# Second batch's O projection in three 16-bit products, with the chunk order around it changed

## The edit

The second batch's attention output is no longer kept in f32: ScalarE writes its high f16 part, VectorE makes the low part from PSUM, right after its first feed-forward chunk. Pool splits O's weights into two f16 parts early. The projection of the second batch is then high x high, high x low and low x high, six matmuls for each tile instead of two in f32. The fourth gate/up chunk now comes ahead of the projection, and three down chunks instead of two come ahead of `transpose_second(1, t)`. The first batch's projection stays in f32.

```diff
--- before.py
+++ after.py
@@ -97,7 +97,9 @@
         o_t = per_batch(sb, "o_t", [P, QUADS, N], F32)
         rsum = [[sb(f"rsum{b}_{t}", [P, H], F32) for t in range(NT)] for b in range(NB)]
         o_n = [[sb(f"o_n{b}_{t}", [P, H, HD], F32) for t in range(NT)] for b in range(NB)]
-        ot = per_batch(sb, "ot", [P, DK, N], F32)
+        ot = sb("ot", [P, DK, N], F32)
+        ot_h, ot_l = (sb(n, [P, DK, N], F16) for n in ("ot_h", "ot_l"))
+        wo_h, wo_l = (sb(n, [P, DK, D], F16) for n in ("wo_h", "wo_l"))
 
         stats = [sb(f"stats{n}", [P, NT, 6], F32) for n in range(2 * NB)]
         mean_var = [sb(f"mean_var{n}", [P, NT, 2], F32) for n in range(2 * NB)]
@@ -183,7 +185,8 @@
         pair_scored, pair_exp = sem("pair_scored"), sem("pair_exp")
         pv_ready, pv_copied, last_pv_copied = sem("pv_ready"), sem("pv_copied"), sem("last_pv_copied")
         back_ready, recip_done, normed = sem("back_ready"), sem("recip_done"), sem("normed")
-        ot_ready, ot_copied = sem("ot_ready"), sem("ot_copied")
+        ot_ready, ot_copied, ot_low = sem("ot_ready"), sem("ot_copied"), sem("ot_low")
+        wo_high, wo_split = sem("wo_high"), sem("wo_split")
         wo_ready, bo_added, res_done = sem("wo_ready"), sem("bo_added"), sem("res_done")
         squares_done, largest_found, flags_made, flags_counted, flag_set = (sem(n) for n in (
             "squares_done", "largest_found", "flags_made", "flags_counted", "flag_set"))
@@ -287,6 +290,13 @@
 
                 nc.gpsimd.tensor_tensor(lo[1][:], second_f[:, n], hi[1][:], ALU.subtract).then_inc(done, 1)
 
+            def split_wo():
+
+                pool.wait_ge(w_loaded["o"], 16)
+                nc.gpsimd.tensor_copy(wo_h[:], w_f["o"][:]).then_inc(wo_high, 1)
+                pool.wait_ge(wo_high, 1)
+                nc.gpsimd.tensor_tensor(wo_l[:], w_f["o"][:], wo_h[:], ALU.subtract).then_inc(wo_split, 1)
+
             def add_bo(b):
 
                 pool.wait_ge(xn_done, b + 1)
@@ -332,6 +342,7 @@
             for padded in neg_max:
                 nc.gpsimd.memset(padded[:], 0.0).then_inc(pads_ready, 1)
             rstd_of(1)
+            split_wo()
             pool.wait_ge(k_hi, DK + 1)
             second_low(0, k_l, k_h, k_lo)
             pool.wait_ge(q_stacked[0], 16 * 3)
@@ -467,6 +478,9 @@
                 dve.wait_ge(recip_done, n + 1)
                 nc.vector.tensor_tensor(o_n[b][t][:], heads[:, :, 0:HD],
                                         rsum[b][t][:].unsqueeze(2).to_broadcast([P, H, HD]), ALU.mult).then_inc(normed, 1)
+
+            def second_ot_low(t):
+                tile_low(ot_h, ot_l, 1, t, ot_copied, ot_low)
 
             def xt_low_second(b, t):
                 tile_low(xt_h[b], xt_l[b], b, t, xt2_hi, xt2_lo)
@@ -547,6 +561,9 @@
                 divide(1, t)
             for f in range(EARLY):
                 hidden(0, f)
+                if f == 0:
+                    for t in range(NT):
+                        second_ot_low(t)
             residual_and_stats(1)
             for f in range(EARLY, FT):
                 hidden(0, f)
@@ -631,8 +648,8 @@
                 nc.scalar.activation(hi[:, :, P * t:P * (t + 1)],
                                      way_out(b, t).rearrange("p (k q) -> p k q", k=DK), ACT.Copy).then_inc(done, 1)
 
-            def copy_ot(b, t):
-                tile_high(ot[b], b, t, ot_ready, ot_copied)
+            def ot_high(t):
+                tile_high(ot_h, 1, t, ot_ready, ot_copied)
 
             def xt_high_second(b, t):
                 tile_high(xt_h[b], b, t, xt2_ready, xt2_hi)
@@ -674,7 +691,7 @@
             for s in range(END):
                 if s == OUT_STEP + 1:
                     act.wait_ge(ot_ready, NT)
-                    nc.scalar.activation(ot[0][:].rearrange("p k t -> p (k t)"), bank(FIRST_OUT_BANK),
+                    nc.scalar.activation(ot[:].rearrange("p k t -> p (k t)"), bank(FIRST_OUT_BANK),
                                          ACT.Copy).then_inc(ot_copied, NT)
                 behind = s in (LAG, LAG + 1, STEPS)
                 if 0 < s < STEPS and not behind:
@@ -697,7 +714,7 @@
             nc.scalar.activation(table_out[:], eps[:], ACT.Silu)
             gate_silu(0, 0)
             for t in range(NT):
-                copy_ot(1, t)
+                ot_high(t)
             for f in range(FT):
                 if f > 0:
                     gate_silu(0, f)
@@ -903,12 +920,19 @@
 
             def project_o(b, t):
                 pe.wait_ge(ot_copied, NT * b + t + 1)
-                pe.wait_ge(w_loaded["o"], 16)
-                if b == 0 and t > 0:
-                    pe.wait_ge(reduced_max, 2 * STEPS)
-                for k in range(DK):
-                    last = nc.tensor.matmul(way_out(b, t), ot[b][:, k, P * t:P * (t + 1)], w_f["o"][:, k, :],
-                                            start=(k == 0), stop=(k == DK - 1))
+                if b == 0:
+                    pe.wait_ge(w_loaded["o"], 16)
+                    if t > 0:
+                        pe.wait_ge(reduced_max, 2 * STEPS)
+                    terms = [(ot, w_f["o"])]
+                else:
+                    pe.wait_ge(wo_split, 1)
+                    pe.wait_ge(ot_low, t + 1)
+                    terms = [(ot_h, wo_h), (ot_h, wo_l), (ot_l, wo_h)]
+                for m, (v, w) in enumerate(terms):
+                    for k in range(DK):
+                        last = nc.tensor.matmul(way_out(b, t), v[:, k, P * t:P * (t + 1)], w[:, k, :],
+                                                start=(m + k == 0), stop=(m == len(terms) - 1 and k == DK - 1))
                 last.then_inc(wo_ready, 1)
 
             def count_flags():
@@ -985,14 +1009,15 @@
                 for t in range(NT):
                     transpose_o(1, t)
                 gate_up(0, 2, split)
+                gate_up(0, 3, split)
                 for t in range(NT):
                     project_o(1, t)
-                for f in range(3, FT):
+                for f in range(4, FT):
                     gate_up(0, f, split)
-                down(0, range(NT), range(2), split)
+                down(0, range(NT), range(3), split)
                 for t in range(NT):
                     transpose_second(1, t)
-                down(0, range(NT), range(2, FT - 2), split)
+                down(0, range(NT), range(3, FT - 2), split)
                 gate_up(1, 0, split)
                 gate_up(1, 1, split)
                 down(0, range(NT), (FT - 2, FT - 1), split)
```

## The program it belongs to

```python
def _L0_xattn_ref(tokens, context, Wq, Wk, Wv, Wo, bo):     # 16 heads of 16
    Q, K, V = (_split_heads(t) for t in (tokens @ Wq, context @ Wk, context @ Wv))
    attn = jax.nn.softmax(jnp.einsum('bhnd,bhmd->bhnm', Q, K) * SCALE, axis=-1)
    out = jnp.einsum('bhnm,bhmd->bhnd', attn, V)
    out = out.transpose(0, 2, 1, 3).reshape(b, n, h * d)
    return out @ Wo + bo
...
x = x + _L0_xattn_ref(_layernorm(x), ctx_768, Wq, Wk, Wv, Wo, bo)   # x: (16, 256, 256) f32
x = x + _L0_ffn_ref(_layernorm(x), w_gate, w_up, w_down)            # silu(x wg') * (x wu') wd', 768 hidden
```

## The kernel as it stood

| what | us |
|---|---|
| median of 3 runs | 75.48 (75.31 to 75.75) |
| the profiled execution | 75.45 |
| its span, slowest core | 73.6 (cores: 72.2 to 73.6) |
| PE busy | 64.9 (88%) |
| VectorE busy | 49.3 (67%) |
| ScalarE busy | 41.2 (56%) |
| Pool busy | 31.4 (43%) |
| O projection (line 910), share of the chain that ended last | 5% |

### Profiler output for the unedited kernel

One profiled execution on the slowest core, in us unless ns is written; L12 is line 12 of the kernel. 1 busy time (PEld: TensorE's weight loads), 2 busy tenths in 40 slices (PEclk: granted clock), 3 DMA queues, 4 the chain that ended last, 5 costly groups with the idle time before them and its releaser, 6 DMA issues.

```text
span 73.6 us, 1557 instructions; the slowest of 8 cores (72.2 to 73.6 us)
## 1 busy us (share of the span) xinstructions
PE 64.9 (88%) x579; PEld 43.1 (59%) x579; DVE 49.3 (67%) x113; ACT 41.2 (56%) x82; POOL 31.4 (43%) x42
## 2 busy tenths in 40 slices
PE   1997398999999599999999899999999999999910
PEld 1996364764654243334545365546888897988600
DVE  4506616539586849889899999815849792596730
ACT  0530035267275788887777988939192664375300
POOL 5942510306445009999999980300037427000000
PEclk9999999999999999999999999999999999999999
DMA  0996984533597800699700000000000000031031
GB/s 0 133 287 172 299 185 121 171 99 103 177 98 141 255 14 0 64 154 121 102 0 4 0 0 9 0 0 0 0 9 0 0 0 0 0 107 36 0 108 52
DMA packets 5944, 5.56 MB, mean 76 GB/s; under 512 B 560, under 2 KB 5168, under 8 KB 5936
## 3 DMA queue, kind: packets, MB, share of 16 engines
q1 hardware_dynamic: 3600, 3.28, 16.0%
q0 software_dynamic: 1328, 1.18, 13.0%
q10 hardware_dynamic: 1008, 0.98, 5.5%
HBM read 4.52 MB, written 0.52 MB: 69 GB/s over the span
## 4 chain that ended last, share of the span: by engine, by line
PE 67%; DVE 13%; DMA 7%; ACT 5%; issue 3%; POOL 1%; ACTq 0%; DVEq 0%
PE banks L940 14%; PE banks L869 10%; PE banks L792 9%; DMA x<-in_x 7%; DVE neg_max L434 5%; PE banks L910 5%; PE banks L954 5%; PE banks L737 4%; PE banks L806 4%; PE banks L750 3%; PE banks L827 2%; PE banks L772 2%; PE banks L809 2%; PE banks L755 2%; PE banks L900 1%
## 5 line engine op out<-in xcount | busy, mean ns | idle before, releaser
L434 DVE TENSOR_REDUCE neg_max<-banks 128x2 f16<-128x512 f32 x32 | 20.6, 690 | 4.6 <-PE banks L792 4.6
L621 ACT ACTIVATE probs<-banks 128x1024 f32<-128x1024 f32 x16 | 16.2, 1020 | 1.4 <-PE banks L827 1.4
L792 PE MATMUL banks<-k_stack,q_stack 64*128 64x256 f16 x64 | 10.3, 274 | 0.6 <-DVE neg_max L434 0.4
L827 PE MATMUL banks<-q_aug,k_stack 64*128 64x256 f16 x64 | 9.8, 274 | 0.0
L940 PE MATMUL banks<-xt_l,w 128*128 128x256 f16 x48 | 9.2, 273 | 0.1
L940 PE MATMUL banks<-xt_h,w 128*128 128x256 f16 x48 | 9.2, 272 | 0.1
L615 ACT ACTIVATE q_aug<-banks 128x256 f16<-128x256 f32 x16 | 6.1, 383 | 5.0 <-PE banks L809 4.8
L869 PE MATMUL banks<-probs,v_pad 128*32 128x256 f32 x128 | 8.9, 386 | 0.0
L792 PEld LDWEIGHTS banks<-k_stack,q_stack 64*128 64x128 f16 x64 | 3.4, 94 | 8.0 <-DVE neg_max L434 6.1
L366 POOL TENSOR_TENSOR probs<-probs 128x256 f16<-128x256 f32 x6 | 3.9, 670 | 9.4 <-ACT probs L650 9.4
L646 ACT ACTIVATE probs<-banks 128x256 f32<-128x256 f32 x12 | 4.6, 383 | 5.4 <-PE banks L940 4.4
(11 more groups left out here) (88 smaller groups left out, 110.6 us busy)
## 6 DMA issues: line engine op xcount, KB each, us to landing
x<-in_x SPq DMA_DIRECT2D x2, 256.0 KB, 5.9
w<-in_wg POOLq DMA_DIRECT2D x1, 384.0 KB, 6.8
w<-in_wu POOLq DMA_DIRECT2D x1, 384.0 KB, 6.8
w<-in_wd POOLq DMA_DIRECT2D x1, 384.0 KB, 8.4
out<-x SPq DMA_DIRECT2D x3, 128.0 KB, 1.7
ctx_f<-in_ctx_t ACTq DMA_DIRECT2D x2, 128.0 KB, 6.2
wq_f<-in_wq SPq DMA_DIRECT2D x1, 256.0 KB, 6.3
wv_f<-in_wv SPq DMA_DIRECT2D x1, 256.0 KB, 10.0
```

Of the source, the lines that this page charges most:

```text
L434: nc.vector.tensor_reduce(neg_max[s % NEG_MAXES][:, :, HALF * e], bank(MAX_BANK[e]).rearrange("q (h k) -> q h k", h=NT), AXX, ALU.max, neg ...
L621: nc.scalar.activation(probs[b][:, p].rearrange("k e j q -> k e (j q)"), banks[:, first:first + 2, :], ACT.Exp).then_inc(pair_exp, 1)
L792: last = nc.tensor.matmul(bank(MAX_BANK[e])[:, N * h:N * (h + 1)], q_stack[b][half(e), column(b, p), P * h:P * (h + 1)], k_stack[b][half(e ...
L827: last = nc.tensor.matmul(bank(SCORE_BANK[s % 2] + e)[:, N * k:N * (k + 1)], k_stack[b][half(e), column(b, p), P * k:P * (k + 1)], q_aug[s ...
```

## Expected

The prediction took the second batch's chain from residual to low parts as the bound: 0.65 us later start, less 0.25 given back, moves the end 0.4 us; the 0.42 saved on TensorE becomes idle. Forecast 75.85 us, range 75.2 to 76.25.

## Timing with the edit

The kernel now needs 1.8% more time.

The changed kernel takes 76.92 us (median of 4 runs, 76.53 to 77.41); the kernel before took 75.55 us beside it (4 runs, 75.31 to 75.75). The ratio is 1.0185, 95% interval 1.0134 to 1.0236, so the change costs about 1.4 us. The forecast was 75.85 us with a range up to 76.25.

The account below looks back on a forecast made before the run.

Parts of the forecast that it names:

- TensorE saves 0.42 us, 1.73 down to 1.31: Second batch's O projection: twelve f16 matmuls at 1.31 us replace eight f32 passes at 1.73; alone this would give 75.06 us.
- The chunk moved ahead of the projection delays the second batch's chain by 0.65 us: Residual-to-low-parts chain: one more 0.87 us chunk ahead, first projected tile 0.87 to 0.65; start moves from 55.28 to 55.93 us.
- slack of 0.05 to 0.1 us: Second batch's low parts: VectorE ends them at 61.03 us, TensorE needs them at 61.13 us, after its high-part matmuls.
- The 0.25 us that it gave back for slack and better hand-overs: Second batch's chain: allowance against the 0.65 us delay, leaving the low parts about 0.4 us late, at 61.5 us.
- Pool's split is free, VectorE's low parts fit: Pool idles 2.59 us where the split takes 0.60 and 1.15; VectorE's two low parts, 0.38 each, precede the third chunk.
- The end moves by what TensorE's work moves: After the low parts TensorE's work is the same, unbroken until 67.6 us, so the end moves by 0.4 us.

## Looking back

### Why the kernel is slower, and why the prediction was wrong

**The main cause** is that TensorE's program is 8 instructions longer, which moves a transfer of its code onto the output stores; it is not what the instructions compute. Adding 8 such instructions to the kernel before, in its warm-up and for the same work, gave 76.95 us, a ratio of 1.0216; taking 8 out of the changed kernel's warm-up gave 75.44 us, a ratio of 1.0009. Between the last VectorE result and the release by the landed stores the four kernels show 2.40 us (before), 3.47 (after), 3.57 (before with 8 more) and 2.39 (after with 8 fewer). Two kernels more, the 16-bit products with the chunks in the old order and the new order alone in f32, have as many TensorE instructions as the kernel before (1158 matmuls and weight loads, against 1166 in the two long ones) and show 2.51 and 2.53 us.

**The mechanism, as the packet records show it.** Code arrives in instruction packets, and those of 16,384 bytes move with TensorE's instructions, so I take them for TensorE's. Those that matter, on core 5 of before and after and on the slowest core of the two shifted kernels (us):

| kernel | packet | next packet | last store issued | last store packet ends |
|---|---|---|---|---|
| before | 70.35 to 71.26 | 73.33 | 70.65 | 72.33 |
| after | 68.50 to 69.40 | 71.50 to 73.26 | 70.44 | 73.74 |
| before, 8 more | 67.94 to 68.86 | 71.09 to 72.77 | 70.49 | 73.79 |
| after, 8 fewer | 70.41 to 71.52 | 73.68 | 70.64 | 72.58 |

The program holds a second variant of the feed-forward, in f32, which is not executed here; at its end TensorE branches over it. Before, the first of these packets starts only after that branch has begun, together with the release of the last matmuls (69.4 us), and the branch lasts from 69.44 to 72.70 us; the packet behind it comes at 73.33 us, when the stores have landed. After, the first packet came while TensorE was still working, the branch is over at 70.86 us, and the next packet starts at 71.50 us, on top of the stores. A faster branch earned nothing, as nothing waited for it, and moved a transfer into the only stretch where the DMA engines set the end. Whether the first packet starts ahead of the branch or behind it, and that the second follows the end of the branch, held on all cores of all six profiles: ahead in the two slow kernels, behind in the four others. In the two slow ones the last eight or nine packets of the last store start only when the second code packet has ended (within 0.1 us), on all 16 cores; in the four others all store packets have ended before the second code packet starts. That the second packet is set off by the end of the branch is my reading of these times.

The Trainium skill (Runtime: NRT & Kernel Launch, section Instruction fetch mechanics) says that instructions are refilled in 16 KiB blocks of 256, over a DMA queue that the sequencer drives. The packet size agrees with that; no run here shows how many instructions a packet holds. The same section calls the cost of crossing a block "mostly hidden". For TensorE's own work the traces agree: with the packet at 67.94 us in the middle of its last matmuls the feed-forward stretch took 17.28 us, against 17.27. For the kernel they do not: the block behind it held up the stores, and that cost 1.07 us.

**What the changed work did** in the feed-forward was close to the forecast. Taken step by step:

- *TensorE saves 0.42 us, 1.73 down to 1.31.* Right: the twelve 16-bit matmuls took 1.31 us, and with the old order of chunks the feed-forward stretch (from the third gate/up chunk to the last VectorE result) fell from 17.27 to 16.86 us. That kernel took 74.57 us, a ratio of 0.9888 (0.9842 to 0.9935); this is more than the 0.42 us, as its closing steps, from SyncE's release to the end of the span, were 0.37 us shorter too.
- *The chunk moved ahead of the projection delays the second batch's chain by 0.65 us, which with little slack makes the low parts 0.4 us late, and the end as well.* Right in mechanism and result: the residual started 0.66 us later in its stretch, the low parts ended 0.43 us later in it, and the stretch grew by 0.45 us. The order alone, in f32, cost 0.74 us (18.01 us) and a ratio of 1.0088. One term was wrong: the chain had no slack of 0.05 to 0.1 us. TensorE already waited 0.12 us for the low parts in the kernel before, for its low-part matmuls started at 61.09 us, 0.34 us behind the high-part ones at 60.75 us, which take 0.22. The prediction had set a start from the chain of waits, 60.91 us, against VectorE's end from the timeline, 61.03 us, and the same start is 60.75 us in the timeline. The 0.25 us that it gave back for slack and better hand-overs came out near the truth because the chain from the residual to the low parts got 0.23 us shorter (5.52 us against 5.75); no row had been given for that, so the size of this step was in part luck. The change held a gain and threw it away: the chunk that was to cover the wait for the low parts had 0.12 us to cover and made TensorE's waits, at the transposes and at the high and low parts, 0.97 us in all.
- *Pool's split is free, VectorE's low parts fit.* Right: with both in place and the old order, the stretch was 0.41 us shorter, and from the first score matmul to the first gate/up matmul all kernels with Pool's split took the same 34.4 to 34.5 us as the kernel before.
- *The end moves by what TensorE's work moves.* This is the step that failed. The sentence that what follows the low parts "is the same work in both kernels ... so the end moves by 0.4 us" took the stretch behind the last result as a constant. It had grown from 3.14 to 3.84 us: 1.07 us for the store packets that waited behind a code packet, less 0.37 us in the closing steps. The prediction should have asked what else uses the DMA engines in the last 3 us; the profile's page of the kernel before lists instruction queues (q8 with six packets) among the DMA queues.

The sum on the means of the cores is 0.45 + 1.07 - 0.37 = 1.15 us, of which the profiled spans show 1.03 us (the front was 0.1 us quicker). The timed runs give 1.4 us, with an interval of 1.0 to 1.8. The profiled execution of the changed kernel was its fastest, 76.53 us against 75.45 before, a difference of 1.1 us; on the slowest core of each, the stretch behind the last result took 4.22 us after and 2.94 before. So some 0.3 us of the 1.4 lie in executions that no trace shows, and where they lie stays open.

**The 0.37 us that were gained.** From SyncE's release to the end of the span it takes 0.74 us in the three kernels with the old Pool program and 0.37 us in the three with two more Pool instructions. The difference is between Pool's last two instructions, which start 0.45 us apart before and 0.08 us after. In those with more Pool instructions an 8,192-byte instruction packet comes at about 62 us, just behind Pool's last piece, which is missing there in the others, where one comes after the end. That this packet belongs to Pool, and so spares it a wait in the closing steps, is only argued; no run isolated it.

### What to carry to other kernels

Work that is woven in to cover a wait is worth at most the length of that wait, here 0.12 us, and it delays everything behind it in program order: ask first which chain starts at the piece that you push back. When a change adds or removes instructions ahead of a branch or near the end of a program, compare the stretch behind the last result apart from the rest; if it moved, look for instruction packets among the store's, and shift the program by a few cheap instructions before judging the change itself. Here that shift was worth 2% in either direction, more than the change's own work. Other shifts than these 8 instructions were not tried.

### What the runs showed of the hardware

- Eight TensorE instructions without any work of their own cost 1.2 us of span in the kernel before (from the last result to the end, 3.14 to 4.31 us), with the feed-forward stretch unchanged (17.27 and 17.28 us).
- The last two 16,384-byte code packets of a core lasted 0.9 to 1.8 us. Where one fell on the stores, it held up eight or nine of the 144 packets of the last store, on some cores of the first store too; on the slowest core the last store landed 3.8 us after its issue, against 2.2 before.
- The branch over the second variant took 1.0 to 1.6 us where a code packet had come ahead of it, and 3.3 to 3.8 us where the packet came behind its start, on all cores of the six profiles.
- The clock granted to TensorE was at its full level of 2.4 GHz in all of the feed-forward. On some cores it was at 1.2 GHz for the last microseconds, after the last matmul, and this is no mark of the long end: in the changed kernel with 8 fewer instructions, whose end is short, the slowest core has it too, from 72.0 us on.
